# Self-attention over eight images: the order in which the steps of neighbouring images are interleaved

**Profiler page.** How to read it: one execution, slowest core, us unless ns; L and a number is a source line. 1 busy time by engine, 2 the same in 40 slices (tenths; PEclk the granted TensorE clock), 3 DMA queues, 4 the chain that set the end, 5 groups by cost and what they waited for, 6 DMA issues and landing times. The chain is left out here.

```text
span 2086.9 us, 27696 instructions
## 1 busy us (share of the span) xinstructions
PE 1992.0 (95%) x10080; PEld 1387.0 (66%) x10080; DVE 1417.0 (68%) x2111; ACT 1283.0 (61%) x2205; POOL 254.2 (12%) x278
## 2 busy tenths in 40 slices
PE   5999999999999999999999998999999969999997
PEld 4787888854554544545445446888888748888886
DVE  6676676667777777777777756777777535566655
ACT  4344444447777777777777766777777545566554
POOL 2000000021222222122222100000000000000000
PEclk8999999989999999999999999999999989999999
DMA  3234648883565554554445321222221164433441
GB/s 116 89 100 136 213 144 229 252 228 69 110 118 112 121 115 109 107 122 107 107 107 122 110 64 58 86 84 79 82 81 61 51 225 154 152 141 142 152 152 51
DMA packets 136791, 253.43 MB, mean 121 GB/s; under 512 B 23376, under 2 KB 87632, under 8 KB 132688
## 3 DMA queue, kind: packets, MB, share of 16 engines
q1 hardware_dynamic: 128848, 226.45, 39.6%
q0 software_dynamic: 7680, 25.17, 3.5%
q10 hardware_dynamic: 128, 0.03, 0.0%
HBM read 143.81 MB, written 107.24 MB: 120 GB/s over the span
## 5 line engine op out<-in xcount | busy, mean ns | idle before, releaser
L849 DVE TENSOR_REDUCE a_nmax<-a_sm 128x1 f32<-128x1024 f32 x512 | 603.2, 1219 | 186.5 <-PE a_sm L869 186.1
L1136 ACT ACTIVATE p_shared<-a_st 128x512 f32<-128x512 f32 x1024 | 556.7, 597 | 239.5 <-PE a_st L1164 238.4
L1179 PE MATMUL a_pv<-p_shared,a_va 128*32 128x512 f32 x2048 | 272.5, 604 | 0.0
L1164 PE MATMUL a_st<-a_qf,a_kf 121*128 121x512 f32 x704 | 252.4, 437 | 4.6 <-PEq L1203 2.3
L1164 PEld LDWEIGHTS a_st<-a_qf,a_kf 121*128 121x128 f32 x704 | 119.0, 188 | 196.7 <-ACT p_shared L1136 185.7
L869 PE MATMUL a_sm<-a_kf,a_qf 120*128 120x512 f32 x704 | 204.0, 407 | 1.9 <-PEq L249 1.8
L2191 DVE SCALAR_TENSOR_TENSOR x_h_lo<-x_hid,x_wts,x_h_hi 128x512 fp32r<-128x512 f32 x128 | 95.8, 750 | 140.1 <-ACT x_h_hi L2152 140.0
L2281 PE MATMUL x_h_ps<-x_v_hi,x_w 128*128 128x512 f32 x512 | 183.8, 401 | 0.0
L2295 PE MATMUL x_y_ps<-x_h_hi,x_w 128*128 128x512 f32 x512 | 181.3, 396 | 0.0
L2148 ACT ACTIVATE x_hid<-x_h_ps,x_bias 128x512 f32<-128x512 f32 x128 | 88.2, 689 | 139.7 <-PE x_h_ps L2281 139.5
L869 PEld LDWEIGHTS a_sm<-a_kf,a_qf 120*128 120x128 f32 x704 | 131.7, 193 | 38.7 <-DVE a_mrow L862 5.6
(11 more groups left out here) (309 smaller groups left out, 3381.0 us busy)
## 6 DMA issues: line engine op xcount, KB each, us to landing
x_w<-w_d SPq DMA_DIRECT2D x31, 1024.0 KB, 9.0
rel_d<-p_shared SPq DMA_DIRECT2D x12, 2048.0 KB, 11.5
a_qf<-rel_d SPq DMA_DIRECT2D x22, 512.0 KB
a_qf<-rel_d SPq DMA_DIRECT2D x44, 256.0 KB
c_xtok<-in_x SPq DMA_DIRECT2D x8, 1024.0 KB, 6.5
va_d<-c_va SPq DMA_DIRECT2D x16, 512.0 KB, 7.0
a_va<-va_d SPq DMA_DIRECT2D x32, 256.0 KB, 16.3
a_w_st<-in_L_ffn_W POOLq DMA_DIRECT2D x32, 256.0 KB, 4.5
```

The costliest lines, as they stand in the source:

```text
L849: nc.vector.tensor_reduce(nmax[:, h, t:t + 1], sm[k % 2][:], axis=AX.X, op=ALU.max, negate=True).then_inc(sm_read, 1)
L1136: nc.scalar.activation(probs[:, t % 2, h, half * HALF:(half + 1) * HALF], st[half][:], ACT.Exp).then_inc(exp_done, 1)
L1164: nc.tensor.matmul(st[half][:], kf[j][0:ROW_M + 1, h, t * P:(t + 1) * P], qf[j][0:ROW_M + 1, h, 2 * t // TT, half * HALF:(half + 1) * HALF ...
L1179: m = nc.tensor.matmul(pv[32 * h:32 * h + 32, cols], va[j][:, t, h, :], probs[:, t % 2, h, cols], start=t == 0, stop=t == TT - 1, skip_gro ...
```

**Starting point.**

| what | before |
|---|---|
| median of three runs | 2088.24 us |
| profiled execution, its time | 2088.64 us |
| profiled execution, span of the trace | 2086.9 us |
| TensorE matmuls, busy | 1992.0 us (95%) |
| VectorE busy | 1417.0 us (68%) |
| ScalarE busy | 1283.0 us (61%) |
| first score matmul of the self-attention, image 0 | at 1259.42 us |
| first score matmul of image 1 | at 1309.64 us |
| first score matmul of image 2 | at 1362.39 us |
| TensorE busy, 1325.3 to 1378.0 us (one period) | 51.27 of 52.70 us |
| VectorE and ScalarE busy in the same period | 37.57 and 37.12 us |

**Task.**

```python
# after layer 0 (x: its input; attn: 64 columns, conv_out: 192 columns)
x = x + _L0_conv_ref(_gn(x), ...)            # concatenate([conv_out, attn @ attn_w + attn_b])
t = _to_tokens(x)
t = t + _L1_attn_ref(_ln_t(t), W_q, W_k, W_v, W_o, b_o)
...
def _L1_attn_ref(inputs, W_q, W_k, W_v, W_o, b_o):
    Q, K, V = (jnp.einsum("bsd,du->bsu", inputs, W) for W in (W_q, W_k, W_v))
    w = jax.nn.softmax(jnp.einsum("bqu,bku->bqk", Q, K) * scale, axis=-1)
    out = jnp.einsum("bqk,bku->bqu", w, V)
    return jnp.einsum("bsu,ud->bsd", out, W_o) + b_o + inputs
t = t + _L1_ffn_ref(_ln_t(t), ...)
```

**Change tried.** The eight slots of `BETWEEN` are laid anew, with the same steps in them, and the period of image 0 takes a table of its own, `OPENING`. No instruction changes, only the order on each engine. In the steady table `out 3` now stands ahead of `probs 1` and behind `proj 1`, `mix 3` moves from slot 3 to behind the scores of slot 4, `half 0` stands behind `mix 2`, and `vapply 1` and `turn 2` move to slot 5. In `OPENING` `proj 0` stands ahead of the scores of slot 1.

```diff
         BETWEEN = [
-            [("vt", 1, 0), ("out", 2, -1), ("probs", 7, -1), ("norm", 0, 1), ("turn", 0, -1), ("grow", 0, 0)],
-            [("proj", 0, 1), ("half", 3, -1), ("norm", 1, 1), ("grow", 1, 0), ("probs", 0, 0), ("turn", 1, -1), ("mix", 0, 1)],
-            [("mix", 1, 1), ("values", 3, -1), ("probs", 1, 0), ("var", 0, 1), ("out", 3, -1), ("grow", 2, 0), ("vvar", 1, -1), ("proj", 1, 1)],
-            [("probs", 2, 0), ("mix", 2, 1), ("apply", 0, 1), ("half", 0, 0), ("vapply", 1, -1), ("mix", 3, 1), ("grow", 3, 0)],
-            [("var", 1, 1), ("values", 0, 0), ("ut", 0, 1), ("ut", 1, 1), ("grow", 4, 0), ("probs", 3, 0), ("grow", 5, 0), ("turn", 2, -1)],
-            [("q", 0, 1), ("grow", 6, 0), ("res", 0, 0), ("grow", 7, 0), ("v", 0, 1), ("probs", 4, 0), ("half", 1, 0), ("res", 1, 0),
-             ("turn", 3, -1), ("vt", 0, 1), ("apply", 1, 1)],
-            [("out", 0, 0), ("values", 1, 0), ("ut", 2, 1), ("probs", 5, 0), ("out", 1, 0), ("ut", 3, 1), ("k", 0, 1)],
-            [("v", 1, 1), ("q", 1, 1), ("half", 2, 0), ("probs", 6, 0), ("vvar", 0, 0), ("k", 1, 1), ("vapply", 0, 0), ("values", 2, 0)]]
+            [("out", 2, -1), ("probs", 7, -1), ("vt", 1, 0), ("turn", 0, -1), ("grow", 0, 0), ("norm", 0, 1), ("grow", 1, 0)],
+            [("norm", 1, 1), ("proj", 0, 1), ("grow", 2, 0), ("half", 3, -1), ("turn", 1, -1), ("probs", 0, 0), ("mix", 0, 1)],
+            [("mix", 1, 1), ("values", 3, -1), ("var", 0, 1), ("proj", 1, 1), ("out", 3, -1), ("probs", 1, 0)],
+            [("vvar", 1, -1), ("probs", 2, 0), ("apply", 0, 1), ("mix", 2, 1), ("grow", 3, 0), ("half", 0, 0)],
+            [("mix", 3, 1), ("values", 0, 0), ("ut", 0, 1), ("ut", 1, 1), ("probs", 3, 0), ("grow", 4, 0), ("grow", 5, 0)],
+            [("vapply", 1, -1), ("v", 0, 1), ("var", 1, 1), ("q", 0, 1), ("probs", 4, 0), ("turn", 2, -1), ("vt", 0, 1), ("half", 1, 0),
+             ("turn", 3, -1), ("res", 0, 0), ("apply", 1, 1)],
+            [("k", 0, 1), ("values", 1, 0), ("ut", 2, 1), ("out", 0, 0), ("probs", 5, 0), ("ut", 3, 1)],
+            [("out", 1, 0), ("grow", 6, 0), ("grow", 7, 0), ("q", 1, 1), ("v", 1, 1), ("vvar", 0, 0), ("half", 2, 0), ("res", 1, 0),
+             ("probs", 6, 0), ("k", 1, 1), ("vapply", 0, 0), ("values", 2, 0)]]
+        OPENING = [
+            [("grow", 0, 0), ("norm", 0, 1), ("proj", 0, 1)],
+            [("grow", 1, 0), ("mix", 0, 1), ("mix", 1, 1), ("grow", 2, 0), ("norm", 1, 1), ("grow", 3, 0), ("probs", 0, 0)],
+            [("probs", 1, 0), ("proj", 1, 1), ("var", 0, 1)],
+            [("mix", 2, 1), ("half", 0, 0), ("apply", 0, 1), ("probs", 2, 0), ("mix", 3, 1), ("grow", 4, 0)],
+            [("ut", 0, 1), ("ut", 1, 1), ("values", 0, 0), ("probs", 3, 0), ("grow", 5, 0)],
+            [("v", 0, 1), ("var", 1, 1), ("q", 0, 1), ("probs", 4, 0), ("apply", 1, 1), ("res", 0, 0), ("vt", 0, 1)],
+            [("k", 0, 1), ("half", 1, 0), ("ut", 2, 1), ("grow", 6, 0), ("probs", 5, 0), ("out", 0, 0), ("ut", 3, 1), ("values", 1, 0),
+             ("q", 1, 1), ("grow", 7, 0), ("out", 1, 0)],
+            [("vvar", 0, 0), ("v", 1, 1), ("k", 1, 1), ("res", 1, 0), ("half", 2, 0), ("probs", 6, 0), ("vapply", 0, 0), ("values", 2, 0)]]
...
-                steps += [(what, k, b + d, s if d == 0 else 1 - s) for what, k, d in BETWEEN[i]
+                steps += [(what, k, b + d, s if d == 0 else 1 - s) for what, k, d in (OPENING if b == 0 else BETWEEN)[i]
```

**Estimate beforehand.** TensorE was taken to bound the stage, busy 51.27 of 52.70 us a period, so only its idle time could be won. Sum: 2088.2 - 8.8 + 2.8 - 0.5 = 2081.7, say 2081.5 us; range 2076 to 2087 us.

**Outcome.** Change in run time: -0.45%.

The kernel after takes 2081.14 us (median of eight runs, 2078.45 to 2083.25); the kernel before, run beside it, 2088.71 us (eight runs, 2086.93 to 2092.81). The ratio is 0.9955 with a 95% interval of 0.9944 to 0.9966: faster by about 0.4% (the two medians alone give 0.9964).

A forecast was written before the change was run, and what follows sets the result against it.

The forecast's parts named there:

- the main wait: Steady periods: `mix 3` waits for VectorE to read `mix 2`, six times, 8.8 us in all, counted as won.
- the new table puts the scores of slot 4, six matmuls, ahead of `mix 3`, and by then `mix 2` has been read. I count the whole 8.8 us as won.: Slot 4, steady periods: TensorE does six score matmuls before `mix 3`, so its wait for `mix 2` goes; 8.8 us won.
- The load will not start much earlier: Load of the input's second half: starts hardly earlier, since VectorE still takes `out 3` behind `var 0`.
- `out 3` waits some 0.4 us, in seven periods: 2.8 us lost: Before `out 3`: only `proj 1`, about 0.45 us, covers ScalarE's copy of the values where `probs 1` ran; 2.8 us lost.
- I expect 0.5 us won: Image 0: the 2.02 us idle stretch goes, the 2.55 us one grows, `mix 1` waits behind a row maximum; 0.5 us won.
- The way to the other side: ScalarE's fuller slots delay exponentials that scores need: 2 us a period lost against 1.4 won, about 2092 us; slower 0.05.

**Why the prediction was right, and where its steps were not.**

The prediction gave 2081.5 us; 2081.14 us was measured, with 2088.71 us for the kernel before. It had the right place, TensorE's idle time in the middle images, and the main wait went as forecast. That the stage came out at just the 6.5 us of the sum is luck in part: the middle images won 1.2 us more than the terms gave, and the last image lost 1.25 us more, 0.9 us of it for a reason that is not in the order at all.

**The main cause, shown.** TensorE bounds the self-attention, and the measured gain is its idle time in the periods of images 1 to 6. Together they went from 318.28 to 310.66 us, 7.6 us less; with images 0 and 7 the stage won 6.5 us. Before, the transposes of the second half of the input (`mix 3`) stood in front of the scores of slot 4 (the attention scores of the image in hand) and waited in every period, 8.8 us in all, since the PSUM tile was still held by `mix 2`, the transposes ahead of them, and VectorE could not add those to an input that had not landed. Now TensorE does the scores first, and when they are done `mix 2` has been read; it is read no earlier than before, 20.9 to 21.4 us into a period against 20.7 to 21.4 us. The load itself was shown to be the reason: with it cut to one tile of four in the old order, landing after 2.1 us where the full one takes 4.2 us, the six periods took 311.84 us and the kernel 2081.49 us. That the new place of `mix 3` is needed was shown as well: with this entry alone put back in the new table, 8.1 us of that wait returned, the periods took 319.43 us and the kernel 2089.97 us.

**The step that fell short: "the new table puts the scores of slot 4, six matmuls, ahead of `mix 3`, and by then `mix 2` has been read. I count the whole 8.8 us as won."** In the new table both hold, and the wait is gone. As a reason for the gain it is not enough. With `mix 3` moved alone in the old table the six periods took 318.27 us, nothing won; the wait was handed to the scores of slot 4, which need an exponential that came late (4.7 us), and to the transposes behind (1.3 us). Each entry moved with it handed it on again: with the variance of the finished image (`vvar 1`) behind the row maximum 318.98 us, the wait now at the transposes of the normalized tiles (5.2 us), because VectorE did `vapply 1` first; with `vapply 1` and `turn 2` in slot 5 317.55 us, part of it at the projections behind `var 1`; with `apply 0` ahead of `mix 2` and `var 1` in slot 5 315.74 us. So the gain takes more than the new place of `mix 3`. It takes VectorE's order behind the start of the load as well: the row maximum ahead of `vvar 1`, so that the exponential is ready when TensorE wants the scores, and `vapply 1` and `var 1` (the normalization of the finished image and the variance of the next) out of the way of what TensorE waits for. Even with these moved 5.1 us are missing. The Trainium skill, page "Perfetto Trace Analysis", section "Tensor Engine Instruction (MATMUL, LD_WEIGHTS)", says that the execution queues of VectorE and ScalarE are strictly first in, first out; the trace before agrees, as VectorE stood idle for 1.09 us at `mix 2` while `vapply 1` behind it, whose input from GpSimd was ready at 1329.23 us (it started at 1328.22 us and took 1.01 us), began only at 1331.11 us.

**"The load will not start much earlier": right.** The load starts when VectorE has read `out 3`, the last output tiles of the finished image, which frees the buffer. In image 1's period that read begins at 15.40 us after and at 15.44 us before.

**"`out 3` waits some 0.4 us, in seven periods: 2.8 us lost": the wait exists, the loss does not in images 1 to 6.** The profile after has it, 2.3 us in seven waits: 1.2 us in images 1 to 6, half of what was forecast, and 1.1 us in image 7. But with the transposes of the probabilities (`probs 1`) put back in front of `out 3`, the waits of these six went and their periods became 1.1 us longer (311.75 us). `out 3` was read later, 15.75 us into image 1's period, so the load came later, and TensorE waited 3.4 us at `mix 3` further on. These are single profiles, and the kernel's median, 2082.27 us, can't be told from 2081.14 us. A wait ahead of the step that starts a load cannot be taken off the sum without asking when the load then lands.

**The six periods won 7.6 us where the terms gave 8.8 less 2.4, 6.4 us.** Two things are behind the difference. The wait of `out 3` cost 1.2 us less than forecast. And a second wait, which the prediction took for nothing, went with the first: the transposes of the finished image (`turn 0`) had waited 1.1 us in all for VectorE to read the output tiles ahead of them, and the new table puts other transposes (`vt 1`) between. Against that, TensorE's busy time grew by 0.8 us.

**Image 7 was mis-sized, and part of it is the clock.** The forecast had 0.4 us lost there, and the two profiles differ by 1.65 us (61.12 to 62.77 us). The runs with `mix 3` and with `var 1` put back have the new order in image 7 unchanged, as it holds neither step; there it took 61.86 and 61.83 us. So the order costs 0.7 us. The other 0.9 us are one step near the end, the last output product: it took 2.05 us at a granted clock of 0.50 in the profile after, and 1.12 us at 0.93 in the run with `mix 3` put back. Image 7 has no next image, so the projection of the next one (`proj 1`) isn't there to fill slot 2, and `out 3` waits 1.10 us; `turn 2` waits 1.73 us for `vapply 1`; `turn 0` near the end waits 1.24 us where it was 0.42 us. In exchange a wait of 1.53 us for an exponential is gone. With the old table for image 7 alone (and `probs 1` back in the others) it took 61.55 us, and in that run the last output product took 1.48 us where it was 1.10 us before. Without these 0.4 us the old table gives 61.2 us, so it takes the 0.7 us back.

**"I expect 0.5 us won" in image 0: not settled.** The two profiles differ by 0.55 us, but not at the same granted clock: TensorE was granted 0.97 of full speed over image 0 before and 1.00 after. The new order of image 0 took 49.65 to 52.21 us in the four profiles that have it; the old one took 50.22 and 50.00 us in two, and with some of its entries moved 49.93 to 52.46 us in four. The rearranged waits were as forecast (the one ahead of `mix 0`, the first transposes of the next image's input, gone; one of 3.15 us ahead of `proj 0`; one of 1.48 us ahead of `mix 1`), but no gain or loss is shown.

**The way to the other side did not occur in the new table.** The prediction feared fuller slots of ScalarE ahead of the exponentials, 2 us a period. Of the entries it named only `grow 1` had moved; `apply 0` and `grow 3` stood ahead of the exponential of slot 4 in the old table as well. No score step of images 1 to 6 waits for an exponential after. The danger was real, though from VectorE's side and not ScalarE's: the run with `mix 3` moved alone had this wait in all six periods, 4.7 us, because VectorE took the row maximum late.

What stays open: how the last 5.1 us are shared between 315.74 us (the old table with six entries moved) and 310.66 us. That run still waited 2.6 us at `mix 3` (with loads that landed after up to 5.4 us, where the kernel after had at most 4.8 us) and 2.4 us at `turn 3`, a wait of transposes for ScalarE's copy of the ones before, and with `var 1` put back in the new table the six periods were 2.3 us longer; the rest was not tried. The interval of the ratio allows 7 to 12 us of gain, and the stage accounts for 6.5 us of it in one profile of each kernel; the difference is of the size by which the start of the stage varies, 4.8 us over ten profiles, with the same instructions ahead of it.

**What to carry to other kernels.**

When one table orders all engines, moving a waiting instruction alone hands its wait to the next reader of the same late engine; follow that engine's queue from the load onward, and move every item that nobody waits for behind those that somebody does. A short idle stretch of the bounding engine ahead of the step that issues the next load may be free, and filling it can cost time. The last turn of such a pipeline may deserve an order of its own (0.7 us here), since a slot that is full in the middle has holes where the next image is missing.

**What the runs showed of the hardware.**

The time of the load grew less than its size: with 512 KB the load of the second half landed 4.2 us after its issue (median of six), with 128 KB 2.1 us. The Trainium skill, page "DMA: Bandwidth & Descriptors", section "Anatomy of one DMA — SWDGE (gpsimd) path", gives a fit of about 2.0 us plus the bytes over 436 GB/s; by it the estimates would be 3.2 and 2.3 us. These loads are issued by SyncE; the trace agrees for the short one and not for the full one, where the measured 4.2 us decides.

The granted clock of image 0 differs between profiles of one and the same order. These rows are the stretches of the kernel before at 1259.4, 1269 and 1272 us (length, busy and count of TensorE, its weight loads, VectorE, ScalarE and GpSimd, then granted clock, DMA share and GB/s):

```profile
1259.40:1269.00 9.60, 5.01 (x27) 3.82 (x27) 5.84 (x8) 4.61 (x8) 0.00 (x0) 1.00 0.14 50
1269.00:1272.00 3.00, 3.00 (x11) 2.32 (x9) 0.84 (x2) 1.12 (x2) 0.00 (x0) 0.52 0.00 0
1272.00:1309.60 37.60, 37.06 (x204) 31.50 (x202) 25.38 (x58) 27.04 (x46) 3.02 (x3) 0.99 0.19 58
```

After a stretch in which TensorE was busy for 5.01 of 9.60 us it ran for 3 us at 0.52, about the lower level of 1.2 GHz. In the kernel after, TensorE was busy for 3.64 of the first 6.80 us of image 0, and the clock stayed at 1.00 throughout. But in the run with `probs 1` put back, which has the same order for image 0, its first 6.6 us ran at 0.54 and image 0 took 52.21 us. So image 0 alone moves the time by 2.6 us from run to run, as much as some of the moves that were tested, and the last output product of image 7 moves it by another 0.9 us.
